# Expert gates stored to main memory and loaded over 128 partitions, in place of a spreading matmul

## The chip, the cores and the metric

The kernel runs on the 8 cores of one Trainium2 chip. Each core computes two of the sixteen sequences by itself; no core waits for another. The metric is the device time of the slowest core in microseconds. Engines are named as in the profile: PE is TensorE (PEld its weight loads), DVE VectorE, ACT ScalarE, POOL GpSimd, SP SyncE, which here issues all DMAs.

## The reference

Three layers stand one behind the other on x of shape (16, 256, 128): a feed-forward block that begins with attention and ends with a mixture of experts, a retention block, and the first block again with the same weights.

```python
x = x + 0.5 * ffn(layernorm(x))
x = x + retention(layernorm(x))
x = x + 0.5 * ffn(layernorm(x))
```

What matters here is the end of `ffn`: one shared expert for every token, and 31 routed experts of 128 x 128, all computed for every token and then weighted by gates, of which all but the three largest are zero:

```python
shared = gelu(an @ sh_w1 + sh_b1) @ sh_w2 + sh_b2
aff = softmax(an @ router_w + router_b)
topv, topi = top_k(aff, 3)
gates = sum(one_hot(topi, 31) * topv[..., None], axis=-2)
h = gelu(einsum("bsd,edh->besh", an, re_w1) + re_b1)
routed = einsum("bse,besh,ehd->bsd", gates, h, re_w2) + einsum("bse,ed->bsd", gates, re_b2)
return shared + routed + an + attn_out
```

## The kernel before

A core holds its two sequences as two batches of 256 tokens. All layers lie in one program; each engine has its own list of instructions, written out by hand, and engines meet by semaphores. `FFN0` and `FFN1` are the two feed-forward layers (called first and second layer here), `RET` is the retention between them. Products of fp32 operands are made of three fp32r matmuls over split operands (high x high, low x high, high x low); exactness of the gates is kept in the same way, as a high and a low part.

The expert stage of a layer runs over 64 items: item 0 is the shared expert of the first batch, items 1 to 31 its routed experts, item 32 the shared expert and items 33 to 63 the routed experts of the second batch. An item passes these steps:

- `expert_in` (PE, three matmuls, L973 through `product`): the hidden vector, 128 hidden x 256 tokens, into one of three PSUM banks.
- `hidden` (ACT, L841): GELU with bias into one of 16 hidden buffers in SBUF (`hsb`, inside the tile V).
- `spread` (PE, one matmul, L1180): the expert's row of gates, repeated over 128 partitions, into one of two PSUM banks. Its operand is `gT`, which holds the turned gates of a batch, high part in partitions 0 to 31, low part in 32 to 63, zeros behind; `sel` picks the two rows and adds them.
- `gated_by` (DVE, L1657): hidden x gate, the gate from PSUM, in place.
- high part (`hidden_high` on ACT, L856; for the first eight items and every eighth `high_part` on POOL, L645), then low part (`gated_low` on DVE, L1661, three items later).
- `expert_out` (PE, three matmuls, L1189) adds to the batch's result in PSUM.

PE's order in `experts` sets the rhythm: at step e it issues `expert_in` of item e + 8, `spread` of item e + 6, and `expert_out` of item e.

```python
if e + AHEAD < ALL_ITEMS:
    expert_in(layer, e + AHEAD)
while spread_next <= min(e + gate_lead(e), ALL_ITEMS - 1):
    if spread_next % ITEMS:
        spread(layer, spread_next)
    spread_next += 1
```

A `spread` waits until the gating two spreads earlier has read its bank. The gates of the first batch are made before its items; those of the second batch beside the items of the first, in steps tied to items: the router's logits at step 8 of PE (`ROUTE_LOGITS`), one small DVE step after each of items 12 to 26, the transposes of the gates at step 23 of PE (`ROUTE_GT`, L1074), and their copy to `gT` by DVE after item 28 (`gates_out`, L1644).

POOL splits weights of the retention (L565), adds residuals (L607 to L615) and rotates (L585) beside the items. SP, in order: all loads of weights; behind the first attention the weights of the retention (L538), its tables and its output weights `rwo` (L540); the swaps of the second attention (L423); the two halves of the output (L545). `PT`, the tile of the transposed probabilities, and the tiles E 0 to 4 are free in an expert stage; `rwo` is first read late in the retention.

## Time and profile before

| what | us |
|---|---|
| median of 3 runs | 356.36 (356.35 to 356.5) |
| the profiled execution | 356.91 |
| span of its slowest core (core 1) | 355.1 |
| span of the other cores | 351.9 to 354.7 |
| expert stage of the first layer | about 98 to 166 |
| expert stage of the second layer | about 293 to 353 |

Busy in the span of core 1: PE 324.1 us (91%), DVE 284.3 (80%), ACT 258.1 (73%), POOL 184.9 (52%). The granted clock of PE is 0.990 over the span of core 1 and 0.990 to 0.998 over those of all cores.

The profile is that of core 1. "Idle before" is the time in which an engine stood before an instruction, and "<-" names what ended it. Matmuls overlap: one of 256 columns is shown with 0.28 us, but the next starts after a shorter time, so the distance of starts is what a matmul costs in a row of them. DVE's instructions overlap in the same way by some 0.08 us.

### The profile page before, as it was taken

What the parts mean: (1) busy time and instruction counts of PE and PEld (TensorE: products, weight loads), DVE (VectorE), ACT (ScalarE), POOL (GpSimd) and SP (SyncE); (2) the same over time, 40 slices, a digit from 0 to 9 for tenths busy, and PEclk for the clock granted to TensorE, in tenths of its full rate; (3) what the DMA queues carried; (4) which work ended last, traced back from release to release, by engine and by line L of the source; (5) the groups of instructions that cost most, each with busy time, mean ns of one, the idle gap of its engine ahead of it and who ended that gap; (6) DMA issues with size and microseconds to landing.
All of it is one profiled execution on the core that took longest, in us unless ns stands there. A gap on an engine that the chain in (4) does not pass through costs nothing.

```text
span 355.1 us, 7766 instructions; the slowest of 8 cores (351.9 to 355.1 us)
## 1 busy us (share of the span) xinstructions
PE 324.1 (91%) x2656; PEld 282.0 (79%) x2656; DVE 284.3 (80%) x801; ACT 258.1 (73%) x726; POOL 184.9 (52%) x276
## 2 busy tenths in 40 slices
PE   7858889899999899989998889899999999999996
PEld 7646667588788898978888788677778778999995
DVE  3998999958487999898699658878783638799895
ACT  2866998778958787754665757687775786789893
POOL 2346899998373433031248752487798636211100
PEclk9989999999999999999999999899999999999999
DMA  6950220012760000000000000121210000000000
GB/s 136 232 159 8 83 60 31 0 32 71 188 211 0 3 3 0 2 2 0 2 0 2 1 2 30 62 90 62 76 75 31 32 0 2 0 3 3 15 3 16
DMA packets 11320, 15.32 MB, mean 43 GB/s; under 512 B 1936, under 2 KB 6928, under 8 KB 11152
## 3 DMA queue, kind: packets, MB, share of 16 engines
q1 hardware_dynamic: 11280, 14.82, 14.4%
q8 instruction: 21, 0.34, 0.4%
q14 instruction: 19, 0.16, 0.1%
HBM read 10.62 MB, written 0.26 MB: 31 GB/s over the span
## 4 chain that ended last, share of the span: by engine, by line
PE 46%; DVE 23%; POOL 14%; ACT 6%; issue 4%; DMA 4%; SPq 1%; DVEq 0%; POOLq 0%; ACTq 0%
POOL G L628 8%; PE scores L973 7%; PE bank L973 5%; PE bank L1189 4%; PE bank L1004 4%; PE transposes L1189 4%; PE transposes L973 4%; PE scores L1180 4%; DVE gated L1661 4%; POOL E L585 3%; DMA E<-E 3%; DVE V L1657 3%; PE transposes L1048 3%; PE scores L1034 3%; PE bank L1061 2%
## 5 line engine op out<-in xcount | busy, mean ns | idle before, releaser
L766 ACT ACTIVATE G<-scores,negm 128x128 f32<-128x128 f32 (+1 forms) x128 | 52.1, 422 | 16.8 <-DVE negm L1544 16.5
L628 POOL TENSOR_SCALAR G<-G,rinv 128x128 f32<-128x128 f32 (+1 forms) x128 | 61.4, 498 | 4.6 <-DVE rinv L1538 4.6
L1661 DVE TENSOR_TENSOR gated<-V,gated 128x256 fp32r<-128x256 f32 x128 | 61.1, 482 | 0.0
L645 POOL TENSOR_SCALAR gated<-V 128x256 fp32r<-128x256 f32 x30 | 14.9, 499 | 74.4 <-DVE V L1657 70.9
L1657 DVE TENSOR_TENSOR V<-V,scores 128x256 f32<-128x256 f32 x124 | 50.8, 411 | 3.1 <-PE scores L1180 1.2
L856 ACT ACTIVATE gated<-V 128x256 fp32r<-128x256 f32 x98 | 40.4, 413 | 15.4 <-DVE V L1657 14.9
L841 ACT ACTIVATE V<-scores,c_cols 128x256 f32<-128x256 f32 x86 | 39.8, 469 | 7.6 <-PE scores L973 6.0
L1180 PE MATMUL scores<-gates,sel 128*128 128x256 f32 x124 | 37.8, 309 | 6.5 <-DVE V L1657 6.3
L585 POOL TENSOR_TENSOR E<-E 128x512 f32<-128x512 f32 x19 | 25.5, 1341 | 24.4 <-DVE E L1531 14.3
L1034 PE MATMUL scores<-E 64*128 64x128 f32 x384 | 30.4, 292 | 2.7 <-POOL E L585 2.5
L1189 PE MATMUL transposes<-gated,hi_rew 128*128 128x256 f32 x124 | 32.7, 286 | 0.0
L1048 PE MATMUL transposes<-c_identf,G 128*128 128x128 f32 x192 | 27.1, 277 | 5.7 <-POOL G L628 5.6
L1180 PEld LDWEIGHTS scores<-gates,sel 128*128 128x128 f32 x124 | 23.1, 187 | 11.5 <-DVE V L1657 10.5
L1189 PE MATMUL bank<-gated,hi_rew 128*128 128x256 f32 x124 | 31.6, 288 | 0.1
L1034 PEld LDWEIGHTS scores<-E 64*128 64x128 f32 x384 | 24.2, 189 | 8.7 <-issue 5.0
L750 ACT ACTIVATE PT<-transposes 128x768 f32<-128x768 f32 x32 | 26.2, 819 | 4.6 <-PE transposes L1048 4.6
L1048 PEld LDWEIGHTS transposes<-c_identf,G 128*128 128x128 f32 x192 | 21.1, 141 | 9.3 <-POOL G L628 8.6
L582 POOL TENSOR_TENSOR E<-E 128x512 f32<-128x512 f32 x15 | 19.1, 1275 | 16.9 <-DMA E<-E 16.9
L766 ACT ACTIVATION_READ_ACCUMULATOR G<-scores,negm 128x1 f32 x128 | 26.5, 207 | 0.0
L973 PE MATMUL scores<-actH,hi_rew 128*128 128x256 f32 x84 | 23.9, 284 | 0.0
L1189 PEld LDWEIGHTS bank<-gated,hi_rew 128*128 128x128 f32 x124 | 23.0, 189 | 0.9 <-DVE gated L1661 0.5
L973 PE MATMUL scores<-actH,lo_rew 128*128 128x256 f32 x84 | 23.6, 281 | 0.0
(321 smaller groups left out, 1025.0 us busy)
## 6 DMA issues: line engine op xcount, KB each, us to landing
E<-E SPq DMA_DIRECT2D x30, 128.0 KB, 2.1
C<-in_rew SPq DMA_DIRECT2D x8, 256.0 KB, 5.3
E<-in_rew SPq DMA_DIRECT2D x4, 256.0 KB, 3.1
c_decay<-in_decay SPq DMA_DIRECT2D x1, 1024.0 KB, 10.0
G<-in_wv SPq DMA_DIRECT2D x2, 256.0 KB, 6.5
c_ow<-in_ow SPq DMA_DIRECT2D x1, 512.0 KB, 7.9
N<-in_rew SPq DMA_DIRECT2D x2, 256.0 KB, 2.7
E<-in_rwv SPq DMA_DIRECT2D x2, 256.0 KB, 4.9
```

Source lines behind the costliest of these rows:

```text
L585: pool.tensor_tensor(dst, dst, swapped, ALU.add).then_inc(qk_rot.sem, 1)
L628: last = pool.tensor_scalar(w, w, rinv[:, n % NPB, q, h:h + 1], 1.0, ALU.mult, ALU.mult)
L766: last = act.activation(prob[:, u % NPB, h, a:b], S[u % 2][:, h, a:b], ACT.Exp, bias=negm[:, u % 2, q, h:h + 1], accum_out=rsum[:, u % NPB ...
L841: act.activation(hsb[e % NH], h_ps(e), ACT.Gelu, bias=col("shb1") if k == 0 else col("reb1", k - 1)).then_inc(h_out.sem, 1)
L856: act.activation(gated_hi(e), hsb[e % NH], ACT.Copy).then_inc(hi_out_act.sem, 1)
L973: last = pe.matmul(dst, w if tok is None else y, y if tok is None else w, start=k == 0, stop=k == 2)
L1034: last = pe.matmul(S[u % 2][:, h, at:at + P], qk[r, 0, q_at:q_at + P], qk[r, 1, k_at:k_at + P], start=False, stop=at == 2 * P)
L1048: last = pe.transpose(pt_ps[h][:, q * P:(q + 1) * P], w[:, q * P:(q + 1) * P], W["identf"][:, :])
L1180: pe.matmul(gate_ps(e), sel[:, k - 1:k].broadcast_to((PARTS * SLOT, P)), gT[:, batch[g]], start=True, stop=True).then_inc(gb_acc.sem, 1)
L1189: last = pe.matmul(y_ps[g], weights[n][:, at:at + P], h, start=(k, j) == (0, 0), stop=(k, j) == (EXPERTS, 2))
L1657: dve.tensor_tensor(hsb[e % NH], hsb[e % NH], gate_ps(e), ALU.mult).then_inc(hg_out.sem, 1)
L1661: dve.tensor_tensor(gated_lo(e), hsb[e % NH], gated_hi(e).bitcast(F32), ALU.subtract)\
```

## The change

From item 10 on, the gate rows of routed experts take another way. `spread` is issued for items 1 to 9 of a layer alone. The gates are written a third time, whole, into partitions 64 to 95 of the transposed gates; ACT copies these 32 rows from PSUM to SBUF (`gates_exact`, into `gF`, which lies in the sixteenth hidden buffer, so `NH` is 15); SP stores them as a table of 32 x 256 in main memory, one table for each batch and layer; and SP loads rows of that table, two items at a time, each repeated over 128 partitions, into five slots (first layer: three in `PT`, two in `rwo`) or eight (second layer: three in `PT`, five in E). `gated_by` then has both operands in SBUF. A load waits until the gating that used its slot before is done. The transposed gates go to other PSUM banks. `rwo` is loaded behind the first expert stage, the first half of the output is stored between two groups of loads, the matmuls at the kernel's start read another tile of zeros, and the selecting and bias operands have zeros in the third part.

```diff
-NH = 16
+NH = 15
+ROWS_FROM = 10
+OUT_AFTER = ITEMS + 14
...
+        row_groups = [(e, e + 1) for e in range(ROWS_FROM, ITEMS, 2)] + [(ITEMS + 1,)] + \
+            [(e, e + 1) for e in range(ITEMS + 2, ALL_ITEMS, 2)]
+        row_slots = {FFN0: [PT_all[:, j * T:(j + 1) * T] for j in range(3)] + [W["rwo"][:, j * T:(j + 1) * T] for j in range(2)]}
+        row_slots[FFN1] = row_slots[FFN0][0:3] + e_tile[0:5]
...
-        late = ("rcos", "rsin", "decay", "rwo")
+        late = ("rcos", "rsin", "decay")
...
+            def table_out(layer, g):
+                sp.wait_ge(gF_out.sem, gF_out.at(layer, g + 1))
+                sp.dma_start(tables[layer // FFN1][g], gF[gate_rows, :]).then_inc(s_table, 16)
+
+            def rows(layer):
+                for j, group in enumerate(row_groups):
+                    if group[0] == ROWS_FROM:
+                        table_out(layer, 0)
+                        sp.wait_ge(s_table, 16 * (CB * (layer // FFN1) + 1))
+                        sp.wait_ge(c_acc.sem, c_acc.at(layer, UNITS))
+                    if group[0] == ITEMS + 1:
+                        table_out(layer, 1)
+                        sp.wait_ge(s_table, 16 * (CB * (layer // FFN1) + 2))
+                    slots = row_slots[layer]
+                    if j >= len(slots):
+                        sp.wait_ge(hg_out.sem, hg_out.at(layer, routed(row_groups[j - len(slots)][-1]) + 1))
+                    g, k = item(group[0])
+                    n = len(group)
+                    source = tables[layer // FFN1][g][k - 1:k - 1 + n, :].rearrange("e s -> (e s)").unsqueeze(0)
+                    sp.dma_start(slots[j % len(slots)][:, 0:n * SEQ], source.broadcast_to((P, n * SEQ)))\
+                        .then_inc(s_rows[j % len(slots)], 16)
+                    if layer == FFN1 and group[0] == OUT_AFTER:
+                        out_half(0)
...
+            rows(FFN0)
+            sp.wait_ge(hg_out.sem, hg_out.at(FFN0, CB * EXPERTS))
+            sp.dma_start(W["rwo"][:, :], ins["rwo"]).then_inc(s_rwo, 16)
             for u in range(DMA_FROM[FFN1], UNITS):
                 swap_pairs(sp, FFN1, u)
...
+            rows(FFN1)
+            out_half(1)
...
+            pool.memset(HI["rwg"][:, 0:2 * P].bitcast(F32), 0.0).then_inc(s_pool0, 1)
...
+            def gates_exact(layer, g):
+                if g == 1:
+                    act.wait_ge(s_table, 16 * (CB * (layer // FFN1) + 1))
+                elif layer == FFN1:
+                    act.wait_ge(s_table, 16 * CB)
+                act.wait_ge(gT_out.sem, gT_out.at(layer, g + 1))
+                act.activation(gF[gate_rows, :], gT_ps[g][gate_rows, :], ACT.Copy).then_inc(gF_out.sem, 1)
...
                     hidden(layer, e)
+                    if e == IN_TAIL:
+                        gates_exact(layer, 0)
+                    if e == ROUTE_GT + AHEAD:
+                        gates_exact(layer, 1)
...
                 pe.wait_ge(*low_done(layer, e))
+                if e == 0:
+                    pe.wait_ge(gF_out.sem, gF_out.at(layer, 1))
...
-                    while spread_next <= min(e + gate_lead(e), ALL_ITEMS - 1):
-                        if spread_next % ITEMS:
-                            spread(layer, spread_next)
+                    while spread_next <= min(e + gate_lead(e), ROWS_FROM - 1):
+                        spread(layer, spread_next)
                         spread_next += 1
...
             def gated_by(layer, e):
                 s = routed(e)
+                if by_rows(e):
+                    dve.wait_ge(*rows_arrived(layer, group_of[e]))
+                    dve.wait_ge(h_out.sem, h_out.at(layer, e + 1))
+                    dve.tensor_tensor(hsb[e % NH], hsb[e % NH], row_of(layer, e), ALU.mult).then_inc(hg_out.sem, 1)
+                    return
```

## Rows read from the trace of the kernel before

**Rows 1.** Stretch; busy us (x instructions) of PE, PEld, DVE, ACT, POOL; clock.

```profile
118.00:166.00 48.00, 45.18 (x348) 42.12 (x349) 45.18 (x127) 34.79 (x89) 12.88 (x15) 1.00 0.01 1
147.00:163.00 16.00, 14.62 (x109) 13.12 (x108) 15.84 (x39) 10.01 (x26) 3.49 (x4) 1.00 0.01 2
324.00:346.00 22.00, 22.00 (x187) 22.00 (x186) 19.71 (x54) 19.52 (x51) 1.54 (x3) 1.00 0.03 8
```

**Rows 2.** Timeline, PE, second layer: start, us, engine, line, operation.

```profile
324.03 0.28 PE L1180 MATMUL scores<-gates,sel 128*128 128x256 f32 x1
...
324.87 0.28 PE L1180 MATMUL scores<-gates,sel 128*128 128x256 f32 x1
```

**Rows 3.** Timeline, DVE, second layer, second batch: middle and end.

```profile
325.18 0.42 DVE L1657 TENSOR_TENSOR V<-V,scores 128x256 f32<-128x256 f32 x1
...
326.02 0.42 DVE L1657 TENSOR_TENSOR V<-V,scores 128x256 f32<-128x256 f32 x1
...
347.96 0.41 DVE L1657 TENSOR_TENSOR V<-V,scores 128x256 f32<-128x256 f32 x1
...
348.62 0.41 DVE L1657 TENSOR_TENSOR V<-V,scores 128x256 f32<-128x256 f32 x1
```

**Rows 4.** Timelines, PE, ACT and DVE at the second batch's router.

```profile
108.86 0.28 PE L973 MATMUL scores<-actL,hi_rew 128*128 128x256 f32 x1
109.83 0.39 PE L1180 MATMUL scores<-gates,sel 128*128 128x256 f32 x1 [0.69 <-DVE V L1657]
...
110.88 0.18 PE L973 MATMUL bank<-hi_router,actH 128*128 128x32 f32 x1
...
108.83 0.47 ACT L841 ACTIVATE V<-transposes,c_cols 128x256 f32<-128x256 f32 x1
...
111.72 0.22 DVE L1595 TENSOR_TENSOR E<-bank,c_rbrow 128x62 f32<-128x62 f32 x1 [1.28 <-PE bank L973]
...
306.68 0.22 DVE L1595 TENSOR_TENSOR E<-bank,c_rbrow 128x62 f32<-128x62 f32 x1 [1.28 <-PE bank L973]
```

**Rows 5.** Groups, DVE, 97 to 166 us: busy us, mean ns, idle before.

```profile
L1661 DVE TENSOR_TENSOR gated<-V,gated 128x256 fp32r<-128x256 f32 x64 | 33.4, 526 | 0.0
L1657 DVE TENSOR_TENSOR V<-V,scores 128x256 f32<-128x256 f32 x62 | 25.1, 407 | 0.5 <-PE scores L1180 0.5
```

**Rows 6.** Timelines, POOL and DVE, first layer, one POOL instruction.

```profile
127.42 1.29 POOL L565 TENSOR_TENSOR lo_rwv<-E,hi_rwv 128x512 fp32r<-128x512 f32 x1 [3.02 <-ACT hi_rwv L725]
...
127.63 0.40 DVE L1657 TENSOR_TENSOR V<-V,scores 128x256 f32<-128x256 f32 x1
127.96 1.04 DVE L1661 TENSOR_TENSOR gated<-V,gated 128x256 fp32r<-128x256 f32 x1
```

**Rows 7.** Timeline, DVE, both layers: second batch's gates, item 33.

```profile
127.30 0.41 DVE L1644 CAST gates<-bank 128x256 fp32r<-128x256 f32 x1
...
130.79 0.41 DVE L1657 TENSOR_TENSOR V<-V,scores 128x256 f32<-128x256 f32 x1
...
320.35 0.42 DVE L1644 CAST gates<-bank 128x256 fp32r<-128x256 f32 x1
...
323.52 0.42 DVE L1657 TENSOR_TENSOR V<-V,scores 128x256 f32<-128x256 f32 x1 [0.22 <-PE scores L1180]
```

**Rows 8.** DMA issues: KB each, median us to landing.

```profile
c_decay<-in_decay SPq DMA_DIRECT2D x1, 1024.0 KB, 10.0
...
out_x<-N SPq DMA_DIRECT2D x2, 128.0 KB, 1.9
```

**Rows 9.** Ten loads of L527, 30 to 88 us.

```profile
DMA to landing us min/median/max: 2.2/2.7/4.2
```

**Rows 10.** Timelines, SP and DVE, about the gating of item 10.

```profile
93.43 0.59 SPq L540 DMA_DIRECT2D c_decay<-in_decay  x1
...
107.41 0.41 DVE L1657 TENSOR_TENSOR V<-V,scores 128x256 f32<-128x256 f32 x1
```

**Rows 11.** The page's second part: GB/s in 40 slices.

```profile
GB/s 136 232 159 8 83 60 31 0 32 71 188 211 0 3 3 0 2 2 0 2 0 2 1 2 30 62 90 62 76 75 31 32 0 2 0 3 3 15 3 16
```

More of the change, by code:

```diff
@@ L274, in build @@
         onrm = [N_[:, k * T:(k + 1) * T].rearrange("p (h q v) -> p h q v", h=2, q=2) for k in (0, 1)]
+        tables = [[nc.dram_tensor(f"gates{layer}{g}", (SLOT, SEQ), F32, kind="Internal").ap() for g in range(CB)]
+                  for layer in (FFN0, FFN1)]
         BK = [ctx.enter_context(nc.psum_tensor(f"bank{j}", [P, 512], F32)) for j in range(2)]
@@ L323, in build, with row_of, rows_arrived @@
         logits_ps = (four[1], proj_ps)
-        gT_ps = (four[2][0:PARTS * SLOT, 0:SEQ], proj_ps[0:PARTS * SLOT, 0:SEQ])
+        gT_ps = (pt_ps[0][0:PARTS * SLOT, 0:SEQ], four[3][0:PARTS * SLOT, 0:SEQ])
+        gate_rows = slice(2 * SLOT, 3 * SLOT)
+        row_groups = [(e, e + 1) for e in range(ROWS_FROM, ITEMS, 2)] + [(ITEMS + 1,)] + \
+            [(e, e + 1) for e in range(ITEMS + 2, ALL_ITEMS, 2)]
+        group_of = {e: j for j, group in enumerate(row_groups) for e in group}
+        row_slots = {FFN0: [PT_all[:, j * T:(j + 1) * T] for j in range(3)] + [W["rwo"][:, j * T:(j + 1) * T] for j in range(2)]}
+        row_slots[FFN1] = row_slots[FFN0][0:3] + e_tile[0:5]
+        def row_of(layer, e):
+            j = group_of[e]
+            k = row_groups[j].index(e)
+            return row_slots[layer][j % len(row_slots[layer])][:, k * SEQ:(k + 1) * SEQ]
+        def rows_arrived(layer, j):
+            slots = len(row_slots[layer])
+            uses = len(range(j % slots, j + 1, slots))
+            first = len(range(j % slots, len(row_groups), len(row_slots[FFN0]))) if layer == FFN1 and j % slots < len(row_slots[FFN0]) else 0
+            return s_rows[j % slots], 16 * (first + uses)
         def by_act(layer, u):
@@ L342, in build @@
         gate_ps = lambda e: four[2 + routed(e) % 2][:, 0:SEQ]
+        by_rows = lambda e: e % ITEMS and e >= ROWS_FROM
         ex_n = lambda e: e + 1 - (e + 1) // ITEMS + (1 if (e + 1) % ITEMS == 0 else 0)
@@ L357, in build @@
         s_out = sem("s_out")
+        s_table, s_rwo = sem("s_table"), sem("s_rwo")
+        s_rows = [sem(f"s_rows{j}") for j in range(8)]
         n_stat = Signal(sem("n_stat"), [2 * TT, 2 * TT, 2 * TT])
@@ L520, in _, with out_half @@
                 sp.dma_start(raw[n], ins[n]).then_inc(s_weight["small"], 16)
+            def table_out(layer, g):
[20 more added lines that the diff above has]
+                        out_half(0)
+            def out_half(g):
+                sp.wait_ge(x_new.sem, x_new.at(FFN1, g + 1))
+                sp.dma_start(out_v[:, slots_of[g], :], xout[:, slots_of[g], :]).then_inc(s_out, 16)
             def stream(c):
@@ L540, in _ @@
                 sp.dma_start(W[m][:, :], ins[m]).then_inc(s_late, 16)
+            rows(FFN0)
+            sp.wait_ge(hg_out.sem, hg_out.at(FFN0, CB * EXPERTS))
+            sp.dma_start(W["rwo"][:, :], ins["rwo"]).then_inc(s_rwo, 16)
             for u in range(DMA_FROM[FFN1], UNITS):
                 swap_pairs(sp, FFN1, u)
-            for g in range(CB):
-                sp.wait_ge(x_new.sem, x_new.at(FFN1, g + 1))
-                sp.dma_start(out_v[:, slots_of[g], :], xout[:, slots_of[g], :]).then_inc(s_out, 16)
+            rows(FFN1)
+            out_half(1)
             sp.wait_ge(s_out, 16 * CB)
@@ L550, in _ @@
             pool.memset(half_neg[:, :], -0.5).then_inc(s_pool0, 1)
-            pool.memset(g2[:, :, :].bitcast(F32), 0.0).then_inc(s_pool0, 1)
+            pool.memset(HI["rwg"][:, 0:2 * P].bitcast(F32), 0.0).then_inc(s_pool0, 1)
+            pool.memset(g2[:, :, :], 0.0).then_inc(s_pool0, 1)
             pool.memset(aff[:, :, :], -1.0).then_inc(s_pool0, 1)
-            pool.wait_ge(s_pool0, 3)
+            pool.wait_ge(s_pool0, 4)
             count = [0]
@@ L1001, in output @@
                 w = W["rwo"] if layer == RET else W["ow"]
+                if layer == RET and (g, a) == (0, 0):
+                    pe.wait_ge(s_rwo, 16)
                 for c in range(a, b):
@@ L1073, in gates_transposed @@
                 for k, t in enumerate(tiles_of[g]):
-                    last = pe.transpose(gT_ps[g][:, k * P:(k + 1) * P], g2[:, t, :].bitcast(F32), W["identf"][:, :])
+                    last = pe.transpose(gT_ps[g][:, k * P:(k + 1) * P], g2[:, t, :], W["identf"][:, :])
                 last.then_inc(gT_acc.sem, 1)
@@ L1365, in fill @@
                 for _ in range(n):
-                    pe.matmul(ctx_ps[:, 0:2 * P], g2[:, 0, :], g2[:, 0:2, :], start=True, stop=True)
-            pe.wait_ge(s_pool0, 3)
+                    pe.matmul(ctx_ps[:, 0:2 * P], HI["rwg"][:, 0:P], HI["rwg"][:, 0:2 * P], start=True, stop=True)
+            pe.wait_ge(s_pool0, 2)
             fill(FILL_START)
@@ L1810, in shape_constants @@
     sel = np.zeros((PARTS * SLOT, SLOT), f)
-    for j in range(PARTS):
+    for j in range(2):
         sel[j * SLOT + np.arange(EXPERTS), np.arange(EXPERTS)] = 1
@@ L1856 @@
     b2x = np.zeros((PARTS, SLOT, P), np.float32)
[L1857 removed]
+    b2x[:2, :EXPERTS] = a["f_re_b2"][None]
     arrays["b2x"] = b2x.reshape(PARTS * SLOT, P)
```

16 lines of the change are left out of this document (8 added, 8 removed).

## The prediction

> **What bounds the kernel now.** I read the page's groups for the cost of the spreading matmul, then the busy times by stage, then the timelines of TensorE and VectorE in the two expert stages (98 to 166 us, the first layer; 293 to 353 us, the second), because an average over the span hides that these two have different limits.
>
> In the second layer, from 324 to 346 us, TensorE is busy 22.00 of 22.00 us with 187 matmuls and VectorE 19.71 [rows 1]. From one spread to the next lie seven matmuls and 0.84 us [rows 2], so a matmul of 256 columns is worth 0.12 us. VectorE's gating instructions (L1657) keep the same distance, 326.02 - 325.18 = 0.84 us; where TensorE has nothing left to feed they stand 0.66 us apart (347.96 to 348.62) [rows 3]. TensorE bounds this stretch. In the first layer, from 147 to 163 us, VectorE is busy 15.84 of 16.00 us and TensorE 14.62 [rows 1]: VectorE bounds that one. The granted clock is 1.00 in all of these stretches.
>
> **The spreads.** Items 10 to 31 and 33 to 63 lose theirs: 53 matmuls a layer. In the second layer's bound stretch an item falls from 7 x 0.12 = 0.84 to 0.72 us on TensorE, and VectorE's own 0.66 is then close behind. In the first layer's, nothing leaves VectorE: zero there.
>
> **The router.** TensorE's order puts two spreads ahead of the second batch's router matmuls. The spread at 109.83 stood 0.69 us until VectorE had gated an earlier item; the router began after the next, about 110.88, and VectorE stood 1.28 us before its first routing step at 111.72. The second layer repeats this (1.28 us before 306.68) [rows 4]. Without them: the last input matmul goes in at 108.86; three output matmuls end their turn at 108.98 + 0.36 = 109.34; the next input product needs the bank that ACT frees at 108.83 + 0.47 = 109.30, and takes 0.36, to 109.70. The router starts 110.88 - 109.70 = 1.2 us sooner. I take 1.1 us per layer (0 if another operand then comes last, at most 1.28).
>
> **The gating's operands.** L1657 now has one operand in PSUM; after the change both lie in SBUF, as in L1661. In the first layer L1661 averages 526 ns and L1657 407 ns [rows 5]. The timeline says why: while POOL ran its 1.29 us from 127.42, L1657 at 127.63 took 0.40, and L1661 at 127.96 took 1.04 and ended only after POOL [rows 6]. So an instruction with two SBUF operands is held while POOL reads, and one with a PSUM operand is not.
> The Trainium skill, "SBUF — State Buffer", section "Who interferes with whom", states just this against the change: a VectorE instruction with two SBUF inputs contends with a GpSimd instruction that reads SBUF, and one with at most one SBUF input does not. The rows agree (1.04 against 0.40 us). Without that rule the sum below would be 2.8 us lower.
> Price from the rows: a long POOL instruction ran beside one L1657; that turn of 0.33 us is lost (0 if POOL starts inside an L1661, 0.33 if at an L1657); a short one, which ends within one turn, I put at 0.2 between the same bounds. POOL has 15 instructions from 118 to 166 us and 3 from 324 to 346 [rows 1]. First layer: 1.0 before item 28 (three long ones beside an L1657) and 0.6 after it (0 to 5 in all: 15 x 0.33). Second layer: 0.6 before item 28 and 0.6 after.
>
> **The row of item 33.** Rows of a batch exist only after its gates are turned. For the second batch VectorE copies them out after item 28 (L1644: 127.30 + 0.41 = 127.71; 320.35 + 0.42 = 320.77), and item 33 is gated at 130.79 and 323.52 [rows 7], about 3 us later; the spread needed one matmul in between. Now a chain stands there: ACT copies the 32 exact rows (0.47, as its other 256-column read of PSUM takes [rows 4]), SP stores 32 KB, waits, and loads the row of item 33 repeated, 128 KB. No row shows a store of 32 KB or a repeated load. A 128 KB store landed 1.9 us after its issue [rows 8], loads of 192 and 256 KB in 2.2 to 4.2, median 2.7 [rows 9]. I take 1.9 + 2.2 (from 3.8, both at the store's 1.9, to 6.9, the median load's 2.7 for the store and the slowest load's 4.2; near the low end because both are smaller than those and the queue is empty then) and 0.2 for four hand-overs: 0.47 + 1.9 + 2.2 + 0.2 = 4.8 us. VectorE works in order: behind the waiting gating stand the low parts of items 30 on, and TensorE's output matmuls and ACT's high parts behind those.
> First layer: gates out at 127.71 - 1.1 + 1.0 = 127.6, row there at 132.4, item 33 is 132.4 - 130.8 = 1.6 us late. Afterwards VectorE bounds: 0.6 (port) less about 0.5 of stands that an earlier TensorE shortens, and 0.2 because the load for items 34 and 35 is issued 0.45 behind and is twice as long. **First layer: +1.9 us.**
> Second layer: gates out at 320.77 - 1.1 + 0.6 = 320.3, row at 325.1. From there VectorE needs 30 x 0.665 = 20.0 for items 33 to 63, plus 0.4 for the result inside, 0.6 port and 0.2 as above: item 63 at 346.3 against 348.62 now [rows 3]. TensorE, starting 0.8 later, needs 25 x 0.72 = 18 us for the input of item 63 (344), so it isn't last. The end behind it is unchanged. **Second layer: -2.3 us.**
>
> **Item 10.** Second layer: nothing is queued ahead, and the chain's 4.8 us lie beside nine gated items of at least 0.66: no wait. First layer: the 1 MB table issued at 93.43 lands 10.0 us later, at 103.4 [rows 8, 10]; the store is behind it on the same queue. With 1 us for the store's own end and 2.7 for the load, the row is there at 107.1; item 10 is gated at 107.41 [rows 10]. I take 0 (up to 1.5 if store and load each keep their full time after 103.4).
>
> **The rate of the loads.** A group of two items is 256 KB. With many loads queued the core moved 188 and 211 GB/s (slices 11 and 12 [rows 11]): 1.3 us a group, against 2 x 0.69 = 1.4 us of work in the second layer and nearly 2 in the first. I take no wait; the margin is thin.
>
> **At nothing.** Two ACT copies a layer: ACT is busy 34.79 of 48 us and 19.52 of 22 [rows 1], and the wait put before each holds up input activations that run ahead of the gating. TensorE's first output product, which now waits for the first copy, comes after eight input products. The 16th hidden buffer: VectorE's low part trails by three items, the input by eight, so 15 suffice. The load of the output weights, moved behind the first expert stage, has the retention's first seven units to land. The first output half moves up in SP's order, ahead of the loads for item 48 on, which need VectorE's result at item 38: ten items of lead. The extra memset at the start lies under the first loads. Without these covers each would cost under 1 us.
>
> **Sum.** +1.9 - 2.3 = -0.4 us on the profiled execution (356.91 us, span 355.1), which is 0.15% above the median of 356.36. Forecast: 356.0 us.
>
> **Rivals.**
> *Slower: the row chain and the port.* The two stands before item 33 are in series with VectorE. If store and load take 5.7 instead of 4.1 us (each 0.8 more, well within rows 9), both layers lose 1.6: 359.2 us. It decides from the point where the chain passes 5.0 us in each layer. For it: no row shows a store and load in a row, and each long POOL instruction may cost 0.33. Against: the queue is empty, and both transfers are smaller than those that landed in 1.9 and 2.7.
> *Faster: TensorE's relief reaches further.* If store and load land in 3.8 us together (0.3 less in each layer) and POOL's starts fall so that the port costs 0.7 instead of 2.8, the sum is -0.4 - 0.6 - 2.1 = -3.1: 353.3 us. For it: VectorE's 1.28 us stands are plainly there to be had. Against: the first layer is bound by an engine that loses no work.
> *The repeated load is slow.* 128 reads of one line of main memory might run at the 105 GB/s that 1 MB in 10.0 us makes [rows 8]: 2.5 us a group, 15 groups x 1.1 us late in the second layer's second batch and 15 x 0.5 in the first's: 380 us. Nothing in the profile speaks for it but that no such load is there.
> *The spreads were hidden anyway* (VectorE is held back to TensorE's pace by something else in the second layer too): then only the costs remain, 358.6 us; rows 3 speak against it, since VectorE closes up to 0.66 as soon as TensorE is done. I count it with the first rival.
>
> **Chances.** Forecast (354.3 to 357.7) 0.44; slower by chain, port or hidden spreads 0.24; faster 0.25; slow load 0.07. A difference under 0.2%, 0.7 us, can't be told from none. Faster: 0.25 + 0.16 of the forecast = 0.41. Same: 0.17 + 0.04 of the first rival = 0.21. Slower: 0.11 + 0.20 + 0.07 = 0.38. Range 352.3 to 360.5: it leaves out the slow load and the ends of the rivals.
>
> **What would show it.** Spreads: 18 of L1180 instead of 124; second layer, second batch at 0.69 to 0.72 an item. Router: VectorE's stand of 1.28 us down to 0.2. Port: the gating of later items with a mean near that of the low part, long ones beside POOL. Item 33: VectorE standing 1 to 2.5 us for a DMA in each layer. Wrong if item 10 waits too, if waits for DMA stand before many items, or if VectorE in the first layer isn't dense from item 33 to the end.

## The result, and the profile after

The changed kernel takes 364.61 us (median of 4 runs, 363.6 to 367.46) against 356.43 for the kernel before: ratio 1.0236, 95% interval [1.0194, 1.0279]. It is slower by 8 us; the forecast was 356.0 and the range ended at 360.5. The page of its slowest core, core 1, beside the spans of some others:

```profile
span 362.8 us, 7626 instructions; the slowest of 8 cores (353.2 to 362.8 us)
...
PE 319.3 (88%) x2550; PEld 275.0 (76%) x2550; DVE 283.9 (78%) x801; ACT 257.0 (71%) x730; POOL 200.9 (55%) x277
...
PEclk9989899999999996999999999999999999997899
DMA  6850221012965234421000000122220008407360
...
PT<-gates SPq DMA_DIRECT2D x28, 256.0 KB, 4.8
...
E<-gates SPq DMA_DIRECT2D x14, 256.0 KB, 7.3
c_rwo<-gates SPq DMA_DIRECT2D x10, 256.0 KB, 4.0
...
core 2: 354.5 us, clock 0.980
...
core 4: 353.2 us, clock 0.981
```

No engine has become the bound: PE lost 5 us of busy time, DVE kept what it had, and POOL gained 16 us (184.9 before). What is new is that the repeated loads land in 4.0 to 7.3 us (medians of the three groups) where loads of distinct lines took 2.7 [rows 9], that the clock shows two dents (from slice 16 and from slice 37 on), and that the cores now differ by 9.6 us where they differed by 3.2. The view of waits (DVE, core 1; us in total, times, longest) names the place:

```profile
DVE V L1736 <- DMA E<-gates: 7.0, 2, 6.6
...
DVE V L1736 <- DMA PT<-gates: 4.3, 3, 3.4
```

Two long stands, 3.4 us in the first layer and 6.6 in the second, both before item 33. Timelines of SP and DVE in the second layer (start, us, engine, line; in brackets the stand and what ended it); before the change item 33 was gated 3.2 us after the gates [rows 7]:

```profile
323.00 0.41 DVE L1722 CAST gates<-scores 128x256 fp32r<-128x256 f32 x1
...
325.01 0.75 DVE L1744 TENSOR_TENSOR gated<-V,gated 128x256 fp32r<-128x256 f32 x2
332.39 0.43 DVE L1736 TENSOR_TENSOR V<-V,E 128x256 f32<-128x256 f32 x1 [6.64 <-DMA E<-gates]
...
323.90 0.32 SPq L553 DMA_DIRECT2D gates<-V  x1
325.75 2.48 SPq L571 DMA_DIRECT2D E<-gates  x5
328.28 2.37 SPq L571 DMA_DIRECT2D PT<-gates  x3
```

Gates turned at 323.4, the store issued at 323.90 and landed 1.83 us later, the load of item 33's row issued at 325.75 and landed 6.62 us later, at 332.37, with seven loads of 256 KB asked for behind it. Those loads alone don't decide: on five of the eight cores the second layer's load landed in 2.8 to 3.2 us with the same row of loads behind it, on the other three in 5.8 to 6.7; and core 5, one of the five, stood 4.3 us because its store took 3.28 us. The chain that I put at 4.8 us took 9.0 here and 5.7 in the first layer. The stretches around the stand (columns as in [rows 1]):

```profile
326.00:332.00 6.00, 1.63 (x14) 1.42 (x13) 0.00 (x0) 1.20 (x4) 0.72 (x2) 0.94 0.59 100
332.00:338.00 6.00, 4.80 (x23) 4.80 (x23) 4.11 (x12) 3.81 (x11) 0.00 (x0) 0.50 0.78 229
338.00:354.00 16.00, 16.00 (x137) 16.00 (x135) 14.88 (x43) 14.61 (x41) 3.22 (x3) 1.00 0.47 141
```

While DVE stands, PE runs dry; behind the stand its granted clock is 0.50, the 1.2 GHz level. The eight cores stood 2.6 to 5.5 us in the first layer and 2.5 to 6.8 in the second; cores 2, 4 and 7, whose stands were 2.5 to 3.3 us in both, end at 353 to 355 us (352 to 355 before).

The steps of the gain are in the trace as well. Before the router's first step DVE's stand of 1.28 us [rows 4] is down to 0.06 in both layers, and where nothing stops DVE the second layer's items come 0.67 us apart instead of 0.84 [rows 3]:

```profile
111.36 0.22 DVE L1673 TENSOR_TENSOR E<-bank,c_rbrow 128x62 f32<-128x62 f32 x1
...
308.43 0.22 DVE L1673 TENSOR_TENSOR E<-bank,c_rbrow 128x62 f32<-128x62 f32 x1
...
342.39 0.41 DVE L1736 TENSOR_TENSOR V<-V,PT 128x256 f32<-128x256 f32 x1
343.06 0.41 DVE L1736 TENSOR_TENSOR V<-V,PT 128x256 f32<-128x256 f32 x1
```

### The profile page after: what moved, and what is told of

It is laid out like the page before. It is cut to its first block, busy times and chain, and to the rows that moved or that the text cites. A ratio compares the mean times of both kernels' runs of the same rounds, so it can differ in the third digit from the quotient of the medians.

```text
span 362.8 us, 7626 instructions; the slowest of 8 cores (353.2 to 362.8 us)
## 1 busy us (share of the span) xinstructions
PE 319.3 (88%) x2550; PEld 275.0 (76%) x2550; DVE 283.9 (78%) x801; ACT 257.0 (71%) x730; POOL 200.9 (55%) x277
## 3 DMA queue, kind: packets, MB, share of 16 engines
q1 hardware_dynamic: 19248, 28.85, 28.1%
## 4 chain that ended last, share of the span: by engine, by line
PE 29%; DVE 28%; POOL 14%; DMA 10%; issue 9%; ACT 7%; SPq 2%; POOLq 0%; DVEq 0%; ACTq 0%
DVE gated L1744 6%; POOL G L690 6%; PE bank L1048 4%; PE bank L1081 4%; POOL E L647 4%; PE transposes L1125 3%; PE scores L1111 3%; DVE V L1736 3%; PE bank L1138 3%; DMA PT<-gates 2%; DMA gates<-V 2%; PE scores L1048 2%; DMA G<-in_wv 2%; DMA E<-gates 2%; DMA E<-E 2%
## 5 line engine op out<-in xcount | busy, mean ns | idle before, releaser
L1744 DVE TENSOR_TENSOR gated<-V,gated 128x256 fp32r<-128x256 f32 x128 | 58.4, 460 | 2.1 <-POOL gated L707 2.1
L707 POOL TENSOR_SCALAR gated<-V 128x256 fp32r<-128x256 f32 x30 | 18.9, 631 | 69.7 <-DVE V L1736 48.5
L1268 PE MATMUL transposes<-gated,hi_rew 128*128 128x256 f32 x124 | 35.6, 308 | 12.7 <-DVE gated L1744 12.5
L647 POOL TENSOR_TENSOR E<-E 128x512 f32<-128x512 f32 x19 | 30.4, 1602 | 25.2 <-DVE E L1609 15.0
L1268 PE MATMUL bank<-gated,hi_rew 128*128 128x256 f32 x124 | 34.3, 303 | 3.3 <-DVE gated L1744 2.7
L1268 PEld LDWEIGHTS transposes<-gated,hi_rew 128*128 128x128 f32 x124 | 24.1, 194 | 15.3 <-DVE gated L1744 14.9
L1268 PEld LDWEIGHTS bank<-gated,hi_rew 128*128 128x128 f32 x124 | 23.9, 195 | 7.0 <-DVE gated L1744 7.0
L1736 DVE TENSOR_TENSOR V<-V,PT 128x256 f32<-128x256 f32 x57 | 24.1, 423 | 4.3 <-DMA PT<-gates 4.3
L644 POOL TENSOR_TENSOR E<-E 128x512 f32<-128x512 f32 x15 | 19.1, 1277 | 15.0 <-DMA E<-E 15.0
L1048 PE MATMUL scores<-actH,hi_rew 128*128 128x256 f32 x84 | 24.6, 293 | 0.0
L1048 PE MATMUL scores<-actL,hi_rew 128*128 128x256 f32 x84 | 24.1, 287 | 0.0
```

The lines of the kernel that those rows point to most:

```text
L647: pool.tensor_tensor(dst, dst, swapped, ALU.add).then_inc(qk_rot.sem, 1)
L1048: last = pe.matmul(dst, w if tok is None else y, y if tok is None else w, start=k == 0, stop=k == 2)
L1268: last = pe.matmul(y_ps[g], weights[n][:, at:at + P], h, start=(k, j) == (0, 0), stop=(k, j) == (EXPERTS, 2))
L1736: dve.tensor_tensor(hsb[e % NH], hsb[e % NH], row_of(layer, e), ALU.mult).then_inc(hg_out.sem, 1)
L1744: dve.tensor_tensor(gated_lo(e), hsb[e % NH], gated_hi(e).bitcast(F32), ALU.subtract)\
```

## The experiments

The theory after the comparison: the chain in front of item 33 is longer than forecast, because its load repeats one row and shares the queues with a burst of others, and this stand is what the change loses. The rivals: the port costs more than its rows showed; the loads are too slow everywhere; the half clock behind the stands is what costs.

**The second batch's rows from item 42 on.** Items 33 to 41 go back to the spread, so nine items lie beside the chain.

```diff
-[(ITEMS + 1,)] + [(e, e + 1) for e in range(ITEMS + 2, ALL_ITEMS, 2)]
+[(e, e + 1) for e in range(ITEMS + 10, ALL_ITEMS, 2)]
...
-by_rows = lambda e: e % ITEMS and e >= ROWS_FROM
+by_rows = lambda e: e % ITEMS >= (ROWS_FROM if e < ITEMS else 10)
```

> Items 33 to 41 of the second batch are gated by the spreading matmul again, as before the change; items 10 to 31 and 42 to 63 keep the rows from main memory. So the chain copy, store, first load of the second batch has nine items more before its first reader. Theory A (the change loses where DVE stands before item 33: 3.4 and 6.6 us on core 1, with PE's granted clock at half speed for some us behind each stand): both stands go, the granted clock stays at full speed in the second batch, and with nine items of the second layer back at 0.84 instead of 0.72 us (+1.1) the time is 353 to 356 us, under the kernel before. Rival B (the rows cost at every item: the port held against POOL and the rate of the repeated loads): most of the 22 items on rows remain, DVE waits at item 42 or later instead, and the time stays at 360 us or more. Rival C (the stand is not the chain but PE's ring of tiles turned round by the move of the gates' tile): the stand before item 33 remains although its load is no longer waited for.

Measured: 356.53 us, ratio 0.9988 [0.9972, 1.0005]. The 8 us are back. No core stands before item 33 and the clock is whole in the second batch, so the stand is the loss and the loads' rate is not, with 44 of the 53 rows still in use. It is a little above theory A's numbers, because two smaller waits for loads are left (DVE, core 6):

```profile
DVE V L1739 <- DMA PT<-gates: 1.4, 1, 1.4
DVE V L1739 <- DMA E<-gates: 1.3, 1, 1.3
```

**Loads of distinct lines.** All loads read 128 lines of an input.

```diff
-source = tables[layer // FFN1][g][k - 1:k - 1 + n, :] ... .broadcast_to((P, n * SEQ))
+source = ins["rew1"][:, j % 7 * 512:j % 7 * 512 + n * SEQ]
```

> The loads read 128 different lines of an input instead of one row repeated over 128 partitions; size, order, slots and waits are the same (the gating factors are then not the gates). Theory A1 (the repetition of the source makes the loads slow): the load of item 33 lands in about 2.2 us like an earlier load of this size, the stands shrink to some 2 and 2 us, time 353 to 357 us. Theory A2 (the loads are slow because seven or eight of 256 KB are asked for in a burst, whatever they read): item 33's load still takes 3.5 us or more in the first layer and about 6 in the second, and the time stays within 2 us of 364.6.

Measured: 359.76 us, ratio 1.0078 [1.0057, 1.0099]. Item 33's load lands in 2.0 to 3.0 us on all cores and in both layers, though the same loads are queued behind it: theory A1's duration. The time is above its range. In a burst distinct loads are slow too (up to 7.6 us for the last of eight), so items 34 and on wait up to 1.7 us. Besides, all cores show a granted clock of 0.81 late in the second layer, which neither kernel shows; these factors are dense where gates are mostly zero, but the kernel without loads further down has dense factors and no such fall, so its cause and its price stay open. Core 0, late in the second layer:

```profile
337.00:350.00 13.00, 10.81 (x74) 9.81 (x72) 9.41 (x28) 7.51 (x20) 3.38 (x2) 0.81 0.01 4
```

**The first load alone in the queue.** After the load of item 33, SP waits for its landing.

```diff
+if group[0] == ITEMS + 1:
+    sp.wait_ge(*rows_arrived(layer, j))
```

> SP waits until item 33's load has landed before it asks for the next ones; nothing else is changed. If the loads queued behind it delay it (A2), it lands in about 2.2 to 2.7 us, the second layer's stand falls from 6.6 to about 2.5 us and the first's from 3.4 to about 2.5, and the time falls to 357 to 360 us, as long as the next row, asked for 2.5 us later, is not late itself. If the load's time is its own (the row just stored being read 128 times), it takes 3.7 to 6.6 us again and the time is 364 us or more.

Measured: 368.31 us, ratio 1.0323 [1.0299, 1.0346]; both expectations missed. Alone, the load does land sooner, in 2.8 to 3.7 us (4.7 on one core in the second layer), which fits a delay by the loads behind it on the cores where it was slow. But 2.8 is as low as it goes, no lower than on the quick cores of the changed kernel, and item 34 now waits for a second load of its own, 2.2 to 5.3 us more. On core 3, the slowest, DVE's waits for rows come to 18.3 us, where core 1 of the changed kernel has 11.3:

```profile
DVE V L1738 <- DMA PT<-gates: 9.3, 3, 4.3
DVE V L1738 <- DMA E<-gates: 9.0, 2, 5.3
```

**No chain: relief and port.** No stores, no loads, no waits; a constant SBUF tile as the factor.

```diff
-dve.wait_ge(*rows_arrived(layer, group_of[e]))
...
-dve.tensor_tensor(hsb[e % NH], hsb[e % NH], row_of(layer, e), ALU.mult)
+dve.tensor_tensor(hsb[e % NH], hsb[e % NH], W["ow"][:, 0:SEQ], ALU.mult)
```

> Left out: both stores, all loads of rows and every wait on them; from item 10 on the hidden tiles are multiplied by a constant tile in SBUF. What is left of the change is the relief of PE (44 spreads fewer a layer... 22 each of high and low rows aside), the shorter router step and the port that two SBUF operands hold. My sum gives 352.4 us with these terms: 356.4 less 2.2 (router), less about 5.0 (second layer's spreads), plus 3.2 (port). Theory A: 351 to 354 us, no fall of the granted clock in the expert stages. Rival B (port dearer than its rows): 357 us or more.

Measured: 354.02 us, ratio 0.9921 [0.99, 0.9942]. The spreads left out are 53 a layer, where the expectation says 44. The chain, all waits for rows and the half clock behind them are together worth 10.6 us, and what is left still gains 2.5 us in the medians (356.56 before in these runs), where the expectation gave 4.0, with the port at 3.2, and the prediction's own terms give 4.6, with the port at 2.8.

**Relief alone.** The same, with the factor in PSUM.

```diff
-dve.tensor_tensor(hsb[e % NH], hsb[e % NH], W["ow"][:, 0:SEQ], ALU.mult)
+dve.tensor_tensor(hsb[e % NH], hsb[e % NH], gate_ps(ROWS_FROM - 1), ALU.mult)
```

> As the kernel without stores, loads and waits (354.0 us), but the second operand of the product from item 10 on is a tile in PSUM that stays as item 9 left it, not one in SBUF (left out: the gates' values of those items). What is left is the relief of PE and the shorter router step, without a second SBUF operand on DVE. Theory P (two SBUF operands hold POOL off a shared port, as my prediction has it: +1.0 and +0.6 in the first layer, +0.6 and +0.6 in the second, 2.8 us in all): 350.8 to 352 us. Rival (the port holds nothing that ends on the path; POOL has slack): 354 us, within 0.5. Rival 2 (a PSUM operand is itself dearer on DVE, 0.41 us against 0.40): 354.5 to 356 us.

Measured: 349.26 us, ratio 0.9787 [0.9772, 0.9802], below even theory P. The relief is worth 7.6 us and the second SBUF operand 354.02 - 349.26 = 4.8. POOL's groups in the first layer, 97 to 166 us, with the factor in SBUF and then in PSUM (busy, mean ns):

```profile
L638 POOL TENSOR_TENSOR E<-E 128x512 f32<-128x512 f32 x2 | 7.5, 3752 | 7.6 <-DVE E L1548 7.6
L618 POOL TENSOR_TENSOR lo_rwv<-E,hi_rwv 128x512 fp32r<-128x512 f32 x2 | 7.4, 3678 | 0.0
```

```profile
L618 POOL TENSOR_TENSOR lo_rwv<-E,hi_rwv 128x512 fp32r<-128x512 f32 x2 | 2.6, 1288 | 3.0 <-ACT hi_rwv L778 3.0
L638 POOL TENSOR_TENSOR E<-E 128x512 f32<-128x512 f32 x2 | 2.6, 1278 | 7.3 <-DVE E L1548 7.3
```

The same instruction of POOL takes 1.28 us or 3.75. How that reaches the end is in DVE's waits (core 1, whole span, without the chain): the low parts stand for the high part that POOL makes of every eighth item, six times, where with the factor in PSUM they do so once, for 0.3 us.

```profile
DVE gated L1730 <- POOL gated L698: 4.3, 6, 1.6
```

Two of the six, 3.1 us, lie in the first layer. One of them, POOL and then DVE: the POOL instruction that starts at 126.86 ends only 1.15 us after DVE has come to its pause, its high part follows, and DVE's low part has stood 1.55 us.

```profile
126.86 4.60 POOL L618 TENSOR_TENSOR lo_rwv<-E,hi_rwv 128x512 fp32r<-128x512 f32 x1
131.43 0.41 POOL L698 TENSOR_SCALAR gated<-V 128x256 fp32r<-128x256 f32 x1
...
129.90 0.41 DVE L1722 TENSOR_TENSOR V<-V,c_ow 128x256 f32<-128x256 f32 x1
131.87 0.94 DVE L1730 TENSOR_TENSOR gated<-V,gated 128x256 fp32r<-128x256 f32 x1 [1.55 <-POOL gated L698]
```

In the second layer these waits explain 1.2 of the 2.2 us that the second operand costs there; the rest was not traced.

**The port without the relief.** The kernel before, with the constant SBUF tile from item 10 on and all spreads in place.

```diff
-dve.tensor_tensor(hsb[e % NH], hsb[e % NH], gate_ps(e), ALU.mult)
+dve.tensor_tensor(hsb[e % NH], hsb[e % NH], gate_ps(e) if e < 10 else W["ow"][:, 0:SEQ], ALU.mult)
```

> The kernel before, all spreading matmuls in place, but the product from item 10 on reads a constant tile in SBUF instead of the spread gates in PSUM (left out: the gates' values of those items). So the second SBUF operand comes without any relief of PE. Theory A (POOL's instructions beside such products take up to three times as long, and this costs wherever DVE or POOL set the end, 2.5 us in the first layer, but is hidden where PE does, from item 33 on in the second layer): 356.4 plus 2.5 plus about 0.9 in the second layer's first batch, 359 to 360.5 us. Rival (it costs in the second batch of the second layer as well, 2.2 us in that layer): 361 us or more. My prediction's own terms (2.8 us) would give 359.2 us.

Measured: 360.04 us, ratio 1.0094 [1.0065, 1.0122]: theory A. The median core's first layer grows by 3.0 us, the second by 0.7; from item 33 on in the second layer, where PE has no gap, nothing is lost (core 3; compare [rows 1]):

```profile
324.00:346.00 22.00, 22.00 (x188) 22.00 (x187) 20.12 (x54) 19.68 (x51) 2.83 (x5) 1.00 0.03 8
```

**The clock behind the stands.** Filler matmuls keep PE at work.

```diff
 expert_out(layer, e)
+if e == ITEMS - 3:
+    for _ in range(20 if layer == FFN0 else 36):
+        pe.matmul(proj_ps[:, 0:SEQ], HI["shw1"][:, :], actH[:, batch[1]], start=True, stop=True)
```

> The changed kernel as it is, plus filler matmuls on PE (20 in the first layer, 36 in the second, into a tile that nobody reads then) ahead of the output of item 30, so that PE has work while DVE stands before item 33. The chain and its landing are not touched. What it tells apart: whether the stand costs its own length only (theory S) or also the stretch behind it in which PE's granted clock is at half speed, 6.8 us a layer on core 1 (theory S+C). S: the fillers gain nothing, 364 us or more. S+C: the granted clock stays at full speed behind the stand, and the time falls by 2 to 4 us, to 360.5 to 362.5 us.

Measured: 362.47 us, ratio 1.0131 [1.0111, 1.0152], the number of theory S+C; but this kernel can't show what the clock costs. Behind the second layer's stand the clock is whole, yet DVE does no more in the same six us than the changed kernel's did at half clock, 12 instructions, above and here (core 1, with the fillers):

```profile
332.00:338.00 6.00, 6.00 (x54) 6.00 (x53) 4.29 (x12) 3.47 (x10) 0.00 (x0) 1.00 0.77 270
...
330.89 4.44 PE L1316 MATMUL bank<-actH,hi_shw 128*128 128x256 f32 x36
```

The reason is the fillers themselves. They take 4.4 us of PE, and seven cores stood only about 2.6 us in the second layer, since their loads landed in 2.8 to 3.0 us (why they did so here was not settled). On core 1 the row is there at 332.2, and PE is at the fillers until 335.2. From item 33 to the last low part these seven need 25.8 to 26.0 us, where core 1 of the changed kernel needs 25.9; core 2, whose stand of 4.65 us covers the fillers, needs 23.9. So on core 1 the fillers take what the whole clock gives back. The profile is also of a run of 364.33 us, no shorter than the changed kernel's: where the other runs gain their 2 us it doesn't show.

**Only the chain.** Both stores and one load a layer, that of item 33; constant factors elsewhere.

```diff
-sp.dma_start(slots[j % len(slots)][:, 0:n * SEQ], source.broadcast_to((P, n * SEQ)))
+if group[0] == ITEMS + 1:
+    sp.dma_start(slots[j % len(slots)][:, 0:n * SEQ], source.broadcast_to((P, n * SEQ)))
```

> As the kernel without stores, loads and waits (354.0 us), but with the copies, both stores and one load a layer, that of item 33, whose row item 33 waits for; all other items from 10 on are multiplied by a constant tile in SBUF (left out: their gates). So the chain is there by itself: no repeated load of 256 KB is queued behind it or asked for by another core at that time. Theory A (the chain's own length is copy, a store of 1.5 us and a repeated load of 2.9 us, and what comes on top in the changed kernel is the burst of other repeated loads): the load lands in 2.8 to 3.1 us on all cores in both layers, DVE stands about 2.5 us before item 33 in both, PE is not late elsewhere, and the time is 354.0 plus two stands less the 1 to 1.2 us that other waits took in their place in the first layer: 357.5 to 359 us. Rival B (the row just stored is itself slow to read back, burst or not): loads of 3.7 to 6.6 us on some cores again, 361 us or more.

Measured: 361.23 us, ratio 1.0122 [1.0086, 1.0157]. Mixed: in the second layer the load lands in 2.8 to 3.5 us on all cores (theory A), but in the first in 3.2 to 5.1, with nothing else on the core's queues (core 6, both layers):

```profile
134.96 0.42 DVE L1739 TENSOR_TENSOR V<-V,PT 128x256 f32<-128x256 f32 x1 [4.76 <-DMA PT<-gates]
...
331.07 0.42 DVE L1739 TENSOR_TENSOR V<-V,E 128x256 f32<-128x256 f32 x1 [3.09 <-DMA E<-gates]
```

So the chain by itself costs 361.23 - 354.02 = 7.2 of the 10.6 us; the other loads add the remaining 3.4.

The cores of this kernel also show the price of the half clock. Behind the second layer's stand five cores keep the whole clock, and on three it falls to 0.50 for some 3 us (why on these three is not shown). Core 1 and core 3 stood alike before item 33, 3.40 and 3.43 us, and gate the next five items alike. Then DVE adds the first batch's result, which PE turns back at step 33: on core 1 it comes without a wait, on core 3 DVE stands 0.72 us for it (core 1, then core 3: a stretch and the instruction).

```profile
331.00:334.00 3.00, 3.00 (x27) 2.92 (x26) 2.97 (x9) 2.76 (x9) 0.48 (x1) 1.00 0.02 4
...
332.55 0.41 DVE L1541 TENSOR_TENSOR N<-transposes,N 128x256 f32<-128x256 f32 x1
...
329.00:332.00 3.00, 3.00 (x16) 3.00 (x15) 2.25 (x7) 2.19 (x7) 0.00 (x0) 0.50 0.00 0
...
331.32 0.42 DVE L1541 TENSOR_TENSOR N<-transposes,N 128x256 f32<-128x256 f32 x1 [0.72 <-PE transposes L1280]
```

From item 33 to the last low part the five cores need 23.7 us and the three 24.5 to 25.0: 0.8 to 1.3 us for the half clock. In the changed kernel, where core 1 has 0.50 over the whole stretch from 332 to 338 us, the same instruction stands 1.86 us:

```profile
338.37 0.42 DVE L1540 TENSOR_TENSOR N<-transposes,N 128x256 f32<-128x256 f32 x1 [1.86 <-PE transposes L1279]
```

Three more kernels change only what that one load reads.

```diff
-source.broadcast_to((P, n * SEQ))                      # the row just stored
+ins["rew1"][:, 0:n * SEQ]                              # 128 lines of an input
+ins["rew1"][0:1, 0:n * SEQ].broadcast_to(...)          # one line of an input, repeated
+tables[layer // FFN1][0][k - 1:k - 1 + n, :] ...       # a row stored 30 us before, repeated
```

> As the kernel with one load a layer (361.2 us; its load took 3.2 to 5.1 us in the first layer and 2.8 to 3.5 in the second), but that load reads 128 different lines of an input instead of the stored row 128 times; copies, stores, waits and size are the same (left out: the gates of the items from 10 on). Theory A (the repetition makes the load slow even when it is alone on its core): 2.0 to 2.3 us in both layers on all cores, DVE's stands about 1.2 to 1.8 us, time 357 to 359.5 us. Rival B (any 128 KB asked for at this place takes that long): 3 to 5 us in the first layer again, 360.5 us or more.

> The same once more, but the load reads one line of an input 128 times: a repeated row that was not just stored (left out: the gates of the items from 10 on). Theory A (the repetition): as with the stored row, 3.2 to 5.1 us in the first layer, 2.8 to 3.5 in the second, 360.5 to 362 us. Rival C (reading back what was stored 1.5 us earlier): 2.0 to 2.3 us in both layers, 357 to 359.5 us.

> As the kernel with one load a layer of the row just stored (361.2 us), but the load repeats a row of the first batch's table, which was stored some 30 us earlier; the second table is still stored and waited for (left out: the gates of the items from 10 on). Theory A (the row is slow because it was stored just before): 2.8 to 3.3 us as with the repeated line of an input, 357.5 to 359.5 us. Theory B (the place of the tables in main memory is slow to read, whenever they were stored): 3.2 to 5.1 us in the first layer again, 360.5 us or more.

| the load reads | lands in, first layer | second layer | time, us | ratio |
|---|---|---|---|---|
| 128 distinct lines | 2.0 to 2.4 | 2.0 to 2.5 | 356.47 | 0.9977 [0.9961, 0.9994] |
| one input line, repeated | 2.8 to 3.3 | 2.8 to 3.2 | 358.21 | 1.0042 [1.0023, 1.006] |
| an old row, repeated | 2.9 to 4.8 | 2.8 to 3.6 | 359.26 | 1.0062 [1.0019, 1.0105] |
| the row just stored, repeated | 3.2 to 5.1 | 2.8 to 3.5 | 361.23 | 1.0122 [1.0086, 1.0157] |

Core 6 with distinct lines, then with the repeated input line:

```profile
131.63 0.74 DVE L1739 TENSOR_TENSOR V<-V,PT 128x256 f32<-128x256 f32 x1 [1.76 <-DMA PT<-in_rew]
...
326.33 0.43 DVE L1739 TENSOR_TENSOR V<-V,E 128x256 f32<-128x256 f32 x1 [2.16 <-DMA E<-in_rew]
```

```profile
130.41 0.42 DVE L1739 TENSOR_TENSOR V<-V,PT 128x256 f32<-128x256 f32 x1 [2.92 <-DMA PT<-in_rew]
...
323.89 0.43 DVE L1739 TENSOR_TENSOR V<-V,E 128x256 f32<-128x256 f32 x1 [3.19 <-DMA E<-in_rew]
```

Distinct lines land about as theory A said (the stands are longer, 1.7 to 2.6 us); the time, 356.47, is below its range, since some 1 us of each stand is made up behind it: from item 33 to the end the median core needs 33.0 and 23.7 us, against 34.1 and 24.6 without the chain. Repetition costs 0.8 to 1 us for the same 128 KB even with nothing beside it; in the first layer the repeated input line lies between what its theory and its rival said. The step from there to the stored row is in the first layer only. The old row doesn't explain it: its time fits theory A, but three of its eight cores again show 4.4 to 4.8 us, as theory B has it, and its interval overlaps both neighbours. The two kernels that read an input ran on one chip, the two that read a table on two others, and no kernel took the other cores' loads away. What makes reading the tables slow on some cores stays open.

**A version that beats both.** First the two waits left in the late-row kernel are taken out; then the first layer goes back to spreads altogether.

```diff
+ROWS = {0: (16, 10), 2: (10, 10)}   # first version: item of each batch from which rows begin (0: FFN0, 2: FFN1)
+ROWS = {0: None, 2: (10, 10)}       # second version
...
-OUT_AFTER = ITEMS + 14
+OUT_AFTER = ITEMS + 22
```

> As the kernel whose second batch takes rows only from item 42 on (356.5 us), with two waits of its own taken out: in the first layer rows begin at item 16 instead of 10 (DVE stood 0.4 to 2.0 us before item 10 on four cores), and the store of the first half of the output, behind which SP kept the loads of items 48 and on back until 328 to 330 us, is asked for four loads later (DVE stood 0.5 to 1.3 us before item 48 on five cores). Theory A (only these waits are between that kernel and the one with all terms but the chain, 354.0, plus nine items at 0.84 instead of 0.72): 354.5 to 355.5 us, no stand over 0.3 us on DVE from a row. Rival B (loads cost by their number, at whatever place): no change from 356.5.

> As the last kernel, but the first layer is gated by the spreading matmul throughout, without copy, store or loads; only the second layer takes rows (items 10 to 31 and 42 to 63). Theory A (in the first layer the end is set by DVE and POOL, so its rows relieve PE of nothing that ends last and only add the port's 1.0 to 1.6 us): 352.5 to 354 us, the fastest of all so far. Rival R (the first layer gains from the relief as the second does, 0.12 us an item): 356 us or more.

Measured: 355.49 us, ratio 0.9965 [0.9948, 0.9981], and 353.46 us, ratio 0.9904 [0.9883, 0.9925]: theory A's numbers both times, and no core of either stands over 0.5 us before a gating. In the second one the middle of the second layer (core 6, its slowest) holds 59 DVE instructions where [rows 1] held 54:

```profile
324.00:346.00 22.00, 21.95 (x185) 21.65 (x183) 20.53 (x59) 20.53 (x58) 5.45 (x4) 1.00 0.49 140
```

It is 3.4 us faster than the kernel before in the same runs (356.9) and 11 faster than the changed one. The stages of the main kernels, worked out from the starts of DVE's gating and the end of its last low part (us, median over the cores, each column by itself):

| kernel | first layer: items 1 to 29 | 29 to 33 | 33 to end | second layer: 1 to 29 | 29 to 33 | 33 to end |
|---|---|---|---|---|---|---|
| before | 29.3 | 3.2 | 33.3 | 27.1 | 2.8 | 27.0 |
| changed | 29.1 | 5.7 | 33.2 | 26.8 | 6.4 | 25.4 |
| no chain | 28.5 | 3.5 | 34.1 | 26.8 | 2.3 | 24.6 |
| relief alone | 28.1 | 3.2 | 32.3 | 25.9 | 2.3 | 23.4 |
| port alone | 31.1 | 2.6 | 35.1 | 28.0 | 2.7 | 27.0 |
| rows in the second layer only | 29.3 | 3.2 | 33.3 | 26.8 | 2.3 | 25.0 |

Theory A's reason for the second version holds only in the balance: the first layer does gain from the relief (65.8 to 63.6 us in the table), and loses it again to the port. Of the 2.0 us between the two versions, the first expert stage shows 0.5 (66.3 and 65.8 us); 1.3 lies between the two expert stages (129.1 and 127.8 us, medians), and its cause was not looked for.

## Why the prediction was wrong

The step that failed is "The row of item 33", and in it the load: "I take 1.9 + 2.2". The chain's place, its order and DVE's standing behind it were as described, but the load's price was the low end of loads that read distinct lines [rows 9], taken because the transfer is small and the queue empty. The runs show 2.0 to 2.5 us for just such a load, and repeated 2.8 to 5.1 us alone and up to 6.7 in the changed kernel, where four and seven loads of 256 KB are asked for right behind it. That the kernel with one distinct load takes 356.47 us, close to the forecast, is luck: it leaves out the other loads, its port is dearer than forecast and the rest of its chain cheaper. The bound of 4.2 at the upper end was too low as well, because none of its rows was a repeated load.

Step by step, with the chain and the port taken out of my terms: first layer -1.1 - 0.5 = -1.6; second layer item 33 at 323.52 - 1.1 = 322.4 and item 63 at 322.4 + 20.0 + 0.4 = 342.8 against 348.62, -5.8; together -7.4.

- **Spreads and router** (-7.4): 7.6 us measured with relief alone. Right in sum; of it 5.4 us lie in the second layer and 2.2 in the first, where I had given the spreads nothing and the rows show 33.3 to 32.3 from item 33 on.
- **Port** (+2.8): 4.8 measured, 2.5 in the first layer and 2.2 in the second. That DVE and POOL collide is as the rows had it [rows 6]; but I had only DVE held, one turn for each of POOL's instructions. With both DVE instructions of an item reading two SBUF operands POOL is held back too, from 1.29 us to a mean of 3.75, and DVE's low parts then wait for POOL's high parts. The Trainium skill, "SBUF — State Buffer", section "Who interferes with whom", says that this contention is an exclusive lock; the traces agree in both directions, DVE's 1.04 us in [rows 6] and POOL's 4.60 above.
- **Chain and waits for rows** (forecast -0.4 + 7.4 - 2.8 = +4.2): 10.6 measured. Of the 6.4 too much, the repetition and the stored row make 361.23 - 356.47 = 4.8 and the other loads 3.4; the rest of the chain was 1.7 cheaper than forecast (356.47 - 354.02 = 2.5).
- **The clock** has no term in my sum, which reads 1.00 throughout. Behind the second layer's stand on core 1 it was 0.50, and DVE stood 1.86 us for it; this is part of the 10.6.
- **Item 10**, put at no wait: 0.3 to 1.4 us on three cores of the changed kernel, none on the others; a wait there was one of the signs that I had named for being wrong. The store behind the 1 MB table landed as forecast; the first repeated loads were late.
- **The rate of the loads**: no wait of any size but at the bursts. As forecast. The rival of the slow repeated load (380 us) had part of the cause but not the size: it is a matter of the load's latency on some cores, not of its rate.
- **The slower rival** (359.2 us, "decides from the point where the chain passes 5.0 us in each layer") is what came about: 5.7 and 9.0 us on core 1. I saw that mechanism and gave it a price of 1.6 us a layer, from rows of the wrong kind.
- **The first output half**, put at nothing in the changed kernel: it shows no wait there; once the stand was gone it kept loads back until 328 to 330 us and cost up to 1.3 us before item 48.

The two mis-sized terms and the relief make 6.4 + 2.0 - 0.2 = 8.2 of the 8.6 us between forecast and result; the kernel before itself differs by 0.5 between these runs (medians of 356.43 to 356.96).

## What to carry to other kernels

A value that is needed a few microseconds after it is made can't go through main memory without a stand: store and load in a row took 3.5 us at their best here (1.45 + 2.0) and 8.5 at their worst (323.90 to 332.37), in order, on the engine that waits; spread the first items on chip and let the memory path start where enough items cover it (nine did here, except behind the 1 MB table). Price a transfer only from rows of the same access pattern, and where no such row exists let the range reach well past the nearest one. Before an operand moves from PSUM to SBUF, look at what POOL does beside it, and make the change only in the stage where the relief is worth more than the port: here one layer of two.

## What was not expected of the hardware

- 128 KB read as 128 distinct lines lands in 2.0 to 2.5 us, as one input line repeated in 2.8 to 3.3, and as a row of a stored table in 2.8 to 5.1, all with no other load on the core's queue. The kernel before loads 256 KB of distinct lines into E in 2.5 to 2.7 us with nothing beside it; a repeated load of 256 KB never ran alone, and with one other in flight it took 3.0 us at the least.
- The store of the second batch's table, 32 KB, lands in 1.45 to 1.5 us in the first layer on all cores, and in 1.5 to 3.3 in the second.
- An instruction of POOL that takes 1.29 us beside operands in PSUM took 4.60 while DVE's instructions, each with two SBUF operands, followed one another without a pause.
- Behind a stand, in which PE had run dry, its granted clock was 0.50 on some cores and 1.00 on others. DVE paid for the half clock six items later, where it needs a result of PE: 0.7 to 1.2 us on the three cores with one load a layer, none on that kernel's other five, 1.86 on core 1 of the changed kernel.
